# Two-layer graph kernel: x kept in four slots, first-norm work reordered, weight setup parted

**Profile.** One profiled execution on the slowest core, in us unless ns is written; L12 is line 12 of the kernel. 1 busy time (PEld: TensorE's weight loads), 2 busy tenths in 40 slices (PEclk: granted clock), 3 DMA queues, 4 the chain that ended last, 5 costly groups with the idle time before them and its releaser, 6 DMA issues.

```text
span 570.0 us, 10393 instructions
## 1 busy us (share of the span) xinstructions
PE 513.8 (90%) x3610; PEld 473.4 (83%) x3610; DVE 379.0 (66%) x987; ACT 354.5 (62%) x705; POOL 315.2 (55%) x472
## 2 busy tenths in 40 slices
PE   3667999999899999989999999999989999999985
PEld 2566998979888797988889798888979888898975
DVE  2566767677586766758676775867677586767551
ACT  2265838576583857658385765839576583957541
POOL 1133763828376382837648283764828375473834
PEclk9778999999999999999999999999999999999998
DMA  7011121120202112020211202021120202011011
GB/s 248 9 39 41 34 70 42 39 74 6 80 29 74 39 38 75 4 77 32 73 40 40 74 5 88 21 74 39 38 75 22 85 7 75 2 38 37 2 39 37
DMA packets 27541, 27.92 MB, mean 49 GB/s; under 512 B 1378, under 2 KB 26978, under 8 KB 27490
## 3 DMA queue, kind: packets, MB, share of 16 engines
q1 hardware_dynamic: 27490, 27.27, 14.6%
HBM read 18.88 MB, written 8.39 MB: 48 GB/s over the span
## 4 chain that ended last, share of the span: by engine, by line
PE 32%; DVE 26%; ACT 14%; issue 7%; POOL 6%; DVEq 1%; ACTq 0%; POOLq 0%
PE ps_C L658 6%; PE ps_C L654 5%; PE ps_C L659 5%; ACT h L308 4%; DVE bn L441 4%; PE ps_A L672 4%; DVE y_out L543 4%; DVE e L478 3%; PE ps_D L654 3%; ACT h_hi L326 3%; DVE gT_lo L512 3%; ACT att L343 2%; PE ps_D L659 2%; PE ps_D L658 2%; POOL rstd L231 2%
## 5 line engine op out<-in xcount | busy, mean ns | idle before, releaser
L246 POOL TENSOR_SCALAR att<-att,row_inv 128x512 f32<-128x512 f32 x64 | 44.7, 698 | 148.0 <-DVE row_inv L487 147.9
L254 POOL TENSOR_TENSOR rel_lo<-rel,rel_hi 128x512 fp32r<-128x512 f32 x64 | 80.7, 1293 | 7.7 <-ACT rel_hi L371 7.5
L315 ACT ACTIVATE g<-x1p,bias,rstd 128x256 f32<-128x256 f32 x64 | 35.0, 593 | 54.3 <-POOL bias L234 54.3
L658 PE MATMUL ps_C<-h_lo,attT_hi 128*128 128x256 f32 x256 | 66.6, 293 | 0.0
L659 PE MATMUL ps_D<-v_hi,rel_lo 128*128 128x256 f32 x256 | 65.0, 286 | 0.0
L658 PE MATMUL ps_D<-v_lo,rel_hi 128*128 128x256 f32 x256 | 65.0, 286 | 0.0
L659 PE MATMUL ps_C<-h_hi,attT_lo 128*128 128x256 f32 x256 | 63.8, 281 | 0.0
L543 DVE SCALAR_TENSOR_TENSOR y_out<-ps_D,inv_norm,x 128x256 f32<-128x256 f32 x64 | 26.6, 477 | 47.3 <-POOL inv_norm L270 43.7
L343 ACT ACTIVATE att<-e,minus_max 128x512 f32<-128x512 f32 x64 | 46.2, 722 | 18.1 <-DVE minus_max L481 17.0
L491 DVE TENSOR_TENSOR attT_lo<-ps_A,attT_hi 128x512 fp32r<-128x512 f32 x64 | 42.6, 686 | 16.1 <-ACT attT_hi L348 16.1
L658 PEld LDWEIGHTS ps_C<-h_lo,attT_hi 128*128 128x128 f32 x256 | 48.1, 188 | 2.2
(11 more groups left out here) (114 smaller groups left out, 1558.6 us busy)
## 6 DMA issues: line engine op xcount, KB each, us to landing
x_sb<-in_x SPq DMA_DIRECT2D x16, 512.0 KB, 3.5
x_res<-in_x SPq DMA_DIRECT2D x16, 512.0 KB, 3.4
out<-y_out SPq DMA_DIRECT2D x16, 512.0 KB, 3.0
adj_sb<-in_adj SPq DMA_DIRECT2D x1, 1024.0 KB, 7.4
w_stage<-in_L_gnn_W SPq DMA_DIRECT2D x1, 256.0 KB
w_stage<-in_L_gnn_Wq SPq DMA_DIRECT2D x1, 256.0 KB
w_stage<-in_L_gnn_Wk SPq DMA_DIRECT2D x1, 256.0 KB
w_stage<-in_L_gnn_Wv SPq DMA_DIRECT2D x1, 256.0 KB
```

The lines of the kernel that those rows point to most:

```text
L246: pool.tensor_scalar(att[:, t, :], att[:, t, :], row_inv[:, t:t + 1], 1.0, ALU.mult, ALU.mult).then_inc(scaled[t], 1)
L254: pool.tensor_tensor(rel_lo[:, t, :], rel[:, t, :], rel_hi[:, t, :].bitcast(F32), ALU.subtract).then_inc(rel_lo_done[t], 1)
L658: pe.matmul(dst, lhs[k][0], rhs[k][1], start=False, stop=False)
```

**Starting point.**

| what | value |
| --- | --- |
| median of 3 | 570.38 us |
| profiled execution | 571.9 us, span 570.0 us |
| mean granted TensorE clock | 0.981 |
| TensorE matmul busy | 513.8 us (90%) |
| VectorE busy | 379.0 us (66%) |
| ScalarE busy | 354.5 us (62%) |
| GpSimd busy | 315.2 us (55%) |
| HBM read / written | 18.88 MB / 8.39 MB |

**Task.**

```python
h = relu(layernorm(x)) @ W                       # first layer: graph attention
e = leaky_relu(h @ a1 [:, None] + h @ a2 [None, :], 0.2) * adj
att = softmax(e, axis=2)
x = x + elu(att @ h + beta * h)
g = relu(layernorm(x))                           # second layer
q, k, v = g @ Wq.T, g @ Wk.T, g @ Wv.T
rel = adj.T * (q @ k.T)
rel = rel / norm(rel, axis=2)                    # row norm
out = x + rel @ v
```

**Modification.** x of a graph is loaded once, into one of four slots, and stays there until the residual is added; its load waits for the residual of the graph four before. The step has one more graph, `coming`, one further ahead than `later`: VectorE and GpSimd make the moments of the first norm for `coming`, and ScalarE applies them for `later`, a step after. On VectorE the copy of the row norms now stands ahead of those statistics; on GpSimd the power of the row norms stands ahead of the first norm's moments; on ScalarE the first norm's output h0 stands between the two halves of g. `output` is called by halves. In the setup the loads are reordered and have semaphores of their own, `a` is loaded as rows and transposed on TensorE, the first product of h waits for W and a alone, WvT is made ahead of it inside the first step, and G behind the first scores.

```diff
+SLOTS = 4
...
-        step(*(Graph(b) if 0 <= b < B else None for b in range(i - 1, i + 3)))
+        step(*(Graph(b) if 0 <= b < B else None for b in range(i - 1, i + 4)))
...
+            def load_x(b):
+                wait(sp, elu_x_done[1], b.now - SLOTS)
+                sp.dma_start(x_sb[b.slot][:], tiled(x[b.index])).then_inc(x_in[b.slot], DMA)
+
+            load_x(Graph(0))
+            sp.dma_start(W_in, tiled(W)).then_inc(W_a_in, DMA)
+            sp.dma_start(a_rows[0:2 * CT, :], a.rearrange("(t p) o -> t (p o)", p=P)).then_inc(W_a_in, DMA)
+            sp.dma_start(beta_row[0:1, :], beta.rearrange("(o n) -> o n", o=1)).then_inc(W_a_in, DMA)
+            load_x(Graph(1))
+            sp.dma_start(Wv_in, tiled(Wv)).then_inc(Wv_landed, DMA)
+            sp.dma_start(Wq_in, tiled(Wq)).then_inc(Wqk_landed, DMA)
+            sp.dma_start(Wk_in, tiled(Wk)).then_inc(Wqk_landed, DMA)
             sp.dma_start(adj_sb[:], tiled(adj)).then_inc(adj_in, DMA)
...
-                if later:
-                    load_x(later)
-                if nxt:
-                    load_x_res(nxt)
+                if coming:
+                    load_x(coming)
...
                     moments1(1, cur)
-                if later:
-                    moments0(later)
                 if last:
                     inverse_norm(last)
+                if coming:
+                    moments0(coming)
...
                     normalise1(0, cur)
+                if later:
+                    normalise0(later)
+                if cur:
                     normalise1(1, cur)
...
                     upper_h(1, nxt)
-                if later:
-                    normalise0(later)
...
-                                         in1=x_res[:, two(half), :], op0=ALU.min,
+                                         in1=x_sb[b.slot][:, two(half), :], op0=ALU.min,
...
                     statistics1(1, cur)
-                if later:
-                    statistics0(later)
                 if last:
                     copy_norms(last)
-                    output(last)
+                if coming:
+                    statistics0(coming)
+                if last:
+                    output(0, last)
+                    output(1, last)
...
                     if nxt.index == 0:
-                        pe.wait_ge(setup_done, 1)
+                        make_WvT()
+                        pe.wait_ge(W_ext_done, 1)
...
                     turn_s2(nxt)
+                    if nxt.index == 0:
+                        make_G()
```

More of the change, by code:

```diff
@@ L23, in __init__ @@
         self.index, self.before, self.now = b, b, b + 1
-        self.dma_before, self.dma_now = DMA * b, DMA * (b + 1)
+        self.dma_before = DMA * b
+        self.slot, self.x_landed = b % SLOTS, DMA * (b // SLOTS + 1)
 def wait(eng, sem, count):
@@ L65, in build @@
         WT = sb("WT", [CT, C])
+        a_rows = sb("a_rows", [P])
         a_col = sb("a_col", [2 * CT])
@@ L70, in build @@
         WvT_hi, WvT_lo = pair("WvT", [CT, C])
-        x_sb = sb("x_sb", [NT, C])
-        x_res = sb("x_res", [NT, C])
+        x_sb = [sb(f"x_sb{t}", [NT, C]) for t in range(SLOTS)]
         bn0 = sb("bn0", [NT, 6])
@@ L138, in two @@
             return slice(2 * half, 2 * half + 2)
-        weights_in, adj_in = sem("weights_in"), sem("adj_in")
+        W_a_in, adj_in = sem("W_a_in"), sem("adj_in")
+        Wv_landed, Wqk_landed = sem("Wv_landed"), sem("Wqk_landed")
         zeroed, consts_made = sem("zeroed"), sem("consts_made")
-        turned, turned_copied, made = sem("turned"), sem("turned_copied"), sem("made")
-        setup_chain, setup_done = sem("setup_chain"), sem("setup_done")
-        x_in, xres_in = sem("x_in"), sem("xres_in")
+        turned, turned_copied, Wa_made = sem("turned"), sem("turned_copied"), sem("Wa_made")
+        W_hi_done, Wa_hi_done, W_ext_done = sem("W_hi_done"), sem("Wa_hi_done"), sem("W_ext_done")
+        beta_copied, beta_done = sem("beta_copied"), sem("beta_done")
+        WvT_made, WvT_hi_done, WvT_done = sem("WvT_made"), sem("WvT_hi_done"), sem("WvT_done")
+        G_made, G_hi_done, G_done = sem("G_made"), sem("G_hi_done"), sem("G_done")
+        x_in = sems("x_in", SLOTS)
         bn0_done, mom0_done = sem("bn0_done"), sem("mom0_done")
@@ L176, in build @@
         stored = sem("stored")
+        WvT_ps, G_ps = (bank.rearrange("p (t c) -> p t c", t=CT) for bank in (ps_D[:, 1, :], ps_C[:, 1, :]))
         def tiled(w):
@@ L184, in _, with step @@
         def _(sp):
[L185 to L190, removed]
-            sp.dma_start(adj_sb[:], tiled(adj)).then_inc(adj_in, DMA)
[L193 to L201, removed]
-                if later:
-                    load_x(later)
-                if nxt:
-                    load_x_res(nxt)
+            def load_x(b):
[9 more added lines that the diff above has]
+            sp.dma_start(Wk_in, tiled(Wk)).then_inc(Wqk_landed, DMA)
+            sp.dma_start(adj_sb[:], tiled(adj)).then_inc(adj_in, DMA)
+            def step(last, cur, nxt, later, coming):
+                if coming:
+                    load_x(coming)
                 if last:
@@ L275, in residual, with step @@
                 pool.tensor_scalar(x1[:], x1p[:], 1.0, -1.0, ALU.mult, ALU.add).then_inc(x1_done, 1)
-            def step(last, cur, nxt, later):
+            def step(last, cur, nxt, later, coming):
                 if last:
@@ L292, in step @@
                     if nxt.index == 0:
-                        pool.wait_ge(setup_done, 1)
+                        pool.wait_ge(beta_done, 1)
                     for t in range(NT):
@@ L300, in _ @@
             moments0(Graph(0))
+            moments0(Graph(1))
             run_steps(B, step)
@@ L305, in normalise0 @@
             def normalise0(b):
+                wait(act, h0_turned[CT - 1], b.before)
                 act.wait_ge(bias0_done, b.now)
                 for t in range(NT):
-                    ins = act.activation(h0[:, t, :], x_sb[:, t, :], ACT.Relu, bias=bias0[:, t:t + 1],
+                    ins = act.activation(h0[:, t, :], x_sb[b.slot][:, t, :], ACT.Relu, bias=bias0[:, t:t + 1],
                                          scale=rstd0[:, t:t + 1])
@@ L386, in step @@
                     upper_h0T(nxt)
+                    if nxt.index == 0:
+                        upper_WvT()
                 if last:
@@ L429, in step @@
                     exponent(3, nxt)
+                    if nxt.index == 0:
+                        upper_G()
                 if cur:
@@ L432, in step, with upper_WvT, upper_G @@
                     upper_rel(1, cur)
+            def upper_WvT():
+                act.wait_ge(WvT_made, 1)
+                act.activation(WvT_hi[:], WvT_ps, ACT.Copy).then_inc(WvT_hi_done, 1)
+            def upper_G():
+                act.wait_ge(G_made, 1)
+                act.activation(G_hi[:], G_ps, ACT.Copy).then_inc(G_hi_done, 1)
             normalise0(Graph(0))
@@ L450, in statistics0 @@
                 wait(dve, mom0_done, b.before)
-                dve.wait_ge(x_in, b.dma_now)
-                statistics(x_sb, bn0, mom0, range(NT), bn0_done, mom0_done, rstd0_done, b)
+                dve.wait_ge(x_in[b.slot], b.x_landed)
+                statistics(x_sb[b.slot], bn0, mom0, range(NT), bn0_done, mom0_done, rstd0_done, b)
             def statistics1(half, b):
@@ L497, in elu_min @@
                 wait(dve, x1_done, b.before)
-                dve.wait_ge(xres_in, b.dma_now)
                 dve.wait_ge(exp_y_done[half], b.now)
                 dve.scalar_tensor_tensor(out=elu_x[:, two(half), :], in0=half_rows(ps_A, half), scalar=1.0,
-                                         in1=x_res[:, two(half), :], op0=ALU.min,
+                                         in1=x_sb[b.slot][:, two(half), :], op0=ALU.min,
                                          op1=ALU.add).then_inc(elu_x_done[half], 1)
@@ L534, in copy_norms, with output @@
                 dve.tensor_copy(norm_sq[:], norm_ps).then_inc(norm_copied, 1)
-            def output(b):
+            def output(half, b):
                 wait(dve, stored, b.dma_before)
@@ L539, in output, with step @@
                 dve.wait_ge(inv_norm_done, b.now)
-                for t in range(NT):
-                    if t % 2 == 0:
-                        dve.wait_ge(out_done[t // 2], b.now)
+                dve.wait_ge(out_done[half], b.now)
+                for t in (2 * half, 2 * half + 1):
                     ins = dve.scalar_tensor_tensor(out=y_out[:, t, :], in0=rows(ps_D, t), scalar=inv_norm[:, t:t + 1],
                                                    in1=x1[:, t, :], op0=ALU.mult, op1=ALU.add)
-                    if t % 2:
-                        ins.then_inc(out_added[t // 2], 1)
-            def step(last, cur, nxt, later):
+                ins.then_inc(out_added[half], 1)
+            def step(last, cur, nxt, later, coming):
                 if last:
@@ L555, in step @@
                     lower_h0T(nxt)
```

(56 more changed lines are left out.)

**Outcome.** The edit saved 6.5% of the run time.

The changed kernel takes 534.34 us (median of 4; 532.58 to 536.9). Run beside it, the kernel before takes 572.01 us (median of 4). The ratio is 0.9347, with a 95% interval of 0.9283 to 0.9411: 6.5% faster, or 37.7 us. The profiled execution took 536.9 us, with a span of 535.1 us against 570.0 before.

What follows compares the result with a forecast made beforehand. The prediction took TensorE, 90% busy, to bound the kernel. From 570.4 us it subtracted 22 for the steps' waits and 6 for the setup, giving 542 us, between 533 and 554, with a chance of 0.95 for faster by over 1%.

Steps and rivals of the forecast that it cites:

- main cause: Power of the row norms first on GpSimd: output ends about 1.8 us sooner, more than the h_lo wait's 1.2 us.
- The two waits: TensorE in a step: for h_lo before t (15.0 us in 13), from VectorE; for row maxima (9.9), from ScalarE's h0.
- The term for the steps: TensorE's two waits in the steps: nearly 25 us can go, 22 counted, as a new wait may take some.
- The setup: First h product on W and a alone: about 3 us sooner; splits off the path: 2 to 3 more; counted 6.
- The one load of x: Loading x once saves transfers that nothing waited for; no gain counted.
- The way to slower: h0 pushes second half of g onto TensorE's path, 1.2 us in 15 steps; h_lo wait stays: about 583 us, chance 0.02.

**Why the prediction was right in its main cause and short in its sizes.**

It forecast 542 us, within 533 to 554. The kernel takes 534.34 us: the direction holds, and the range by little, as one execution, at 532.58 us, lay below it. The gain was put at 28 us and is 37.7.

**The main cause is the power of the row norms, moved ahead of the first norm's moments on GpSimd.** Done alone on the kernel before, that swap took 570.39 to 547.2 us, 23.2 of the 37.7 us. Undone alone in the changed kernel, it gave 572.95 us, in a single run. Those 38.6 us are not the price of the old order before the change: in that run the first norm's moments also waited 1.24 us for h0, a TensorE wait lasted 2.0 us on average in place of 1.2, and eight steps took another 1.5 us at a lower clock. The prediction had the mechanism right: the power lets VectorE's additions to the output go, behind them stands the copy of the scores, and for h_lo (the low part of h) behind that TensorE waited at the t product (g times G). In the kernel before:

```profile
279.74 1.01 POOL L270 TENSOR_TENSOR inv_norm<-norm_sq,minus_half 128x4 f32<-128x4 f32 x1
...
283.35 0.69 DVE L472 TENSOR_TENSOR h_lo<-ps_A,h_hi 128x512 fp32r<-128x512 f32 x1 [0.67 <-ACT h_hi L326]
```

The t product does not use h_lo: it writes `ps_A`, from which h_lo is still being made, and so it started at 284.09 us, just behind h_lo's end at 284.04. That VectorE's copy of the norms was moved too adds nothing to this wait: with GpSimd's swap alone it was gone.

**The two waits were not separate, as the prediction had them.** This step failed: it put the wait for the row maxima down to h0's place alone, at 0.8 us a step. With the power sooner and h0 where it was, that wait fell from 9.9 to 4.6 us, since the high part of h, h0 (the first norm's output) and the high part of t then came 0.56 us earlier against the t product (3.15 in place of 3.71 us). What h0's move adds is 7.0 us: with h0 put back the changed kernel took 541.32 us, and a step 31.26 us in place of 30.72.

**The term for the steps was sized too low, at 22 us.** This term was mis-sized. It took the 25 us that the profile calls idle on TensorE and held 3 back for a new wait. No new wait came, and the 13 regular steps alone gave 31.4 us, as 24.9 us of idle time vanished and the busy time of the same 2915 matmuls fell by 6.5 (405.84 to 399.34). A wait costs more than its idle time. Here is the one before the t product in the kernel before (timeline on TensorE):

```profile
282.60 0.28 PE L658 MATMUL ps_B<-W_ext_lo,h0T_hi 128*128 128x258 f32 x1
282.71 0.28 PE L659 MATMUL ps_B<-W_ext_hi,h0T_lo 128*128 128x258 f32 x1
284.09 0.49 PE L743 MATMUL ps_A<-gT_hi,G_hi 128*128 128x512 f32 x1 [1.10 <-DVE h_lo L472]
284.43 0.39 PE L744 MATMUL ps_A<-gT_hi,G_lo 128*128 128x512 f32 x1
284.66 0.40 PE L743 MATMUL ps_A<-gT_hi,G_hi 128*128 128x512 f32 x1
```

In a running stream the starts lie 0.12 us apart here and 0.23 us behind it. The wait put 1.38 us between two starts, 1.26 more than the stream needs, and 0.34 us between the next two, 0.11 more: 1.37 us lost where 1.10 is called idle. The last rel product's wait, for the row maxima, loses about 1.0 us where 0.72 is idle. Together that is 2.4 us, as much as a step fell by (33.14 to 30.72). The Trainium skill says in TensorE: Matmul & The Clock Gate, section Step-by-step: what each phase is for, that in a stream one matmul's drain overlaps the next one's fill; the trace agrees, as a matmul here lasts 0.28 us by its record and starts 0.12 us behind the last.

**The setup was counted at 6 us** and is worth about 7. With the old setup in the changed kernel it was 7.6 us by the medians and 4.9 by the traces. TensorE's first product came 4.1 us earlier (9.32 to 5.22; about 3 were counted), the first product of h 6.6 and the first attention 7.2. In the profiled execution the next step took 2.5 us longer than before the change, at a mean granted clock of 0.83 in place of 0.92. In two kernels with the same setup, one with h0 and one with the power put back, that step took 30.3 us at 0.92, as before the change (30.17), so the sooner start does not bring this loss by itself.

**The one load of x** was rightly given nothing: HBM reads fell from 18.88 to 10.49 MB, and no engine had waited for x in the steps. It was not tried alone. The changed kernel with h0 put back, which differs from the one with the power alone by setup, slots, the graph ahead and the place of VectorE's statistics, is 5.9 us faster (541.32 against 547.2 us), no more than the setup's own worth, so the rest of these shows no gain beside it.

**The way to slower** that was named, h0 holding up the second half of g, did not come about: in the changed kernel this half is done 0.68 us before the transposes of g start. It comes about where h0 must also wait for its moments. With both moves on the kernel before, but the moments made in the same step, h0 in one step waited 4.01 us for them, TensorE waited 45.1 us at the transposes of g (3.0 a time, where the prediction had 1.2), and the kernel took 601.5 us in a single run against 574.14. So the moments a graph further ahead are what lets h0 move.

**What to carry to other kernels.**

When the busiest engine waits, follow the wait back through the lists of all engines: here a 1 us power on a side engine stood behind 1.8 us of work that nobody needed yet, and one swap of two lines was worth 23 of 38 us. Size a TensorE wait by the starts of the matmuls around it, not by the idle time that the profile shows. Work may be put into a gap on an in-order queue only if its inputs are ready by then; making them one stage earlier is part of the move, and without it the move costs more than it brings.

**What the runs showed of the hardware.**

The waits of TensorE's weight loads were nearer the truth than those of its matmuls: in the 13 steps before, they sum to 33.1 us (17.7 for h_lo, 15.4 for the row maxima) and the matmuls' to 24.9, while 31.4 us were won; 2.4 us of the weight loads' waits are left after. The Trainium skill says in Perfetto Trace Analysis, section Identifying the Most-Contended Engine, to judge TensorE's headroom by the share of peak arithmetic (MFU) and the busy share of weight loads rather than by that of matmuls. The trace agrees in part: the 31.4 us are 7.3% of those steps, where the matmuls left 5.8% idle (405.84 of 430.82 busy) and the weight loads 13.1%.

Some waits are paid twice. With the power put back in the changed kernel, TensorE in one step waited 2.06 us for h_lo, and the granted clock was 0.93 in the 2 us around its restart and then 0.50, which is the 1.2 GHz level, before it rose again. Eight such steps, at a mean clock of 0.95, took 34.5 us where four others of the same run, with waits of about the same length but at a clock of 1.00, took 33.0 to 33.2. In the kernel before, the wait shown above, of 1.10 us, left the clock at 1.00.
